# Eight slots instead of four for the fetched expert weights of the last stage

### What is the reference?

```python
# x: (128 graphs, 64 nodes, 128)
logits = mean(x, axis=1) @ Wr + br
weights = softmax(softmax(logits) * scale)       # per graph
top_w, top_i = top_k(weights, 2)                 # two of eight experts per graph
top_w = softmax(top_w)
h = gelu(x @ W1[e] + b1[e])                      # 128 -> 256
y = h @ W2[e] + b2[e]                            # 256 -> 128
out = layer_norm(sum of top_w * y + x) * gamma + beta
```

### What was edited?

Four more slots are laid into XN3, the memory that held the rows of the sorted blocks in an earlier stage. Even groups use slots 0 to 3, odd groups slots 4 to 7, so that the transfers and the copy for tile n wait for the second product of tile n - 8. The semaphores that count landed transfers become eight. Operations, their sizes and their order on every engine stay as they are.

```diff
         SLOT = [WEXP[:, 0:4, 0:2 * PIECE], WEXP[:, 4:8, 0:2 * PIECE]] + SLOT
+        SLOT += [XN3[:, i * 16:(i + 1) * 16, :].rearrange("p a b -> p (a b)").bitcast(F16).rearrange("p (k w) -> p k w", k=2 * TOPK) for i in range(4)]
+        SLOTS = 2 * PER
...
-        fetched = [sem(f"D_fetched_{t}") for t in range(PER)]
+        fetched = [sem(f"D_fetched_{t}") for t in range(2 * PER)]
...
                     for t in range(PER):
-                        reached(sp, DD["y"], g.tile(t) - 3)
+                        reached(sp, DD["y"], g.tile(t) - SLOTS + 1)
+                        slot = g.parity * PER + t
                         for k in range(FETCHED):
-                            sp.dma_start(SLOT[t][:, k], expert_weights(experts[k][t])).then_inc(fetched[t], 16)
+                            sp.dma_start(SLOT[slot][:, k], expert_weights(experts[k][t])).then_inc(fetched[slot], 16)
...
             def d_copy(g, t, e):
-                reached(dve, DD["y"], g.tile(t) - 3)
-                nc.vector.tensor_copy(SLOT[t][:, FETCHED], expert_weights(e)).then_inc(DD["copied"], 1)
+                reached(dve, DD["y"], g.tile(t) - SLOTS + 1)
+                nc.vector.tensor_copy(SLOT[g.parity * PER + t][:, FETCHED], expert_weights(e)).then_inc(DD["copied"], 1)
...
-                pe.wait_ge(fetched[t], (g.n + 1) * FETCHED * 16)
+                slot = g.parity * PER + t
+                pe.wait_ge(fetched[slot], (g.half + 1) * FETCHED * 16)
```

More of the change, by code:

```diff
@@ L305, in build @@
         SLOT = [WEXP[:, 0:4, 0:2 * PIECE], WEXP[:, 4:8, 0:2 * PIECE]] + SLOT
+        SLOT += [XN3[:, i * 16:(i + 1) * 16, :].rearrange("p a b -> p (a b)").bitcast(F16).rearrange("p (k w) -> p k w", k=2 * TOPK) for i in range(4)]
+        SLOTS = 2 * PER
+        assert len(SLOT) == SLOTS
         d = Carve(WORK[:, 2048:])
@@ L1667, in d_hidden @@
                     for c in range(FCH):
-                        w = [SLOT[t][:, k, i + c * P:i + (c + 1) * P] for i in W1_AT]
+                        w = [SLOT[slot][:, k, i + c * P:i + (c + 1) * P] for i in W1_AT]
                         last = product(PS[:, t % 2, (c * 2 * TOPK + k) * NODES:(c * 2 * TOPK + k + 1) * NODES], w, x, start=False, stop=(k == 2 * TOPK - 1 and c == FCH - 1))
@@ L1678, in d_out_product @@
                     for c in range(FCH):
-                        w = [SLOT[t][:, k, i + c * D:i + (c + 1) * D] for i in W2_AT]
+                        w = [SLOT[g.parity * PER + t][:, k, i + c * D:i + (c + 1) * D] for i in W2_AT]
                         last = product(PS[:, 2 + t % 2, k * NODES:(k + 1) * NODES], w, (D_GH[t][:, c, k], D_GL[t][:, c, k]), start=False, stop=(k == 2 * TOPK - 1 and c == FCH - 1))
```

### What does the profiler show before the change?

The page is one execution under the profiler, slowest core; times in us unless marked ns, Lnnn a source line. Parts: engine busy times, 40 slices in busy tenths (PEclk is TensorE's granted clock), DMA queues, the critical chain, the costliest instruction groups (busy, mean ns, idle before and its releaser), DMA issues. The chain is left out here.

```text
span 922.1 us, 24891 instructions
## 1 busy us (share of the span) xinstructions
PE 753.2 (82%) x8231; PEld 564.9 (61%) x8231; DVE 576.1 (62%) x1894; ACT 517.1 (56%) x1075; POOL 382.2 (41%) x408
## 2 busy tenths in 40 slices
PE   2899999996789999848999953788874888888882
PEld 1566666664456666625666632566763787888882
DVE  4788888876343433355555525899974465666662
ACT  2777777776454444427777723676752444445541
POOL 4665655653064454520000017877610043444444
PEclk9999999999697666859999975666655898999997
DMA  3811011100000000035767731111001767778881
GB/s 97 228 37 33 19 34 34 34 1 24 1 30 30 23 26 27 33 109 179 241 234 247 241 134 45 39 34 36 26 1 72 287 226 274 291 289 300 301 299 36
DMA packets 99701, 107.25 MB, mean 116 GB/s; under 512 B 18444, under 2 KB 63412, under 8 KB 99640
## 3 DMA queue, kind: packets, MB, share of 16 engines
q1 hardware_dynamic: 94576, 97.28, 31.0%
q0 software_dynamic: 4096, 8.40, 3.1%
q10 hardware_dynamic: 968, 0.79, 0.3%
HBM read 20.71 MB, written 14.16 MB: 38 GB/s over the span
## 5 line engine op out<-in xcount | busy, mean ns | idle before, releaser
L555 POOL TENSOR_TENSOR WORK<-WORK,NEGH 128x4 f32<-128x4 f32 (+1 forms) x144 | 116.1, 810 | 235.9 <-DVE WORK L958 161.2
L627 POOL DMA_INDIRECT WORK<-rows_out,POS x64 | 63.4, 991 | 164.1 <-DMA rows_out<-XN 146.6
L898 ACT ACTIVATE PS<-PS 128x512 f32<-128x512 f32 x64 | 37.9, 592 | 98.3 <-PE PS L1403 98.2
L1189 DVE TENSOR_TENSOR XN<-XN 128x512 f16<-128x512 f32 x72 | 49.9, 692 | 54.8 <-ACT XN L819 54.8
L1401 PE MATMUL PS<-WORK,FW1H 128*128 128x512 f16 x136 | 63.5, 467 | 16.9 <-ACT WORK L782 7.7
L1503 PE MATMUL PS<-SLOT,WORK 128*128 128x8 f32 x512 | 70.5, 278 | 3.2 <-ACT WORK L782 3.0
L613 POOL DMA_INDIRECT rows_in<-XN,POS x64 | 62.4, 975 | 25.3 <-issue 17.2
L1503 PEld LDWEIGHTS PS<-SLOT,WORK 128*128 128x128 f32 x512 | 69.0, 220 | 4.9 <-ACT WORK L782 4.7
L1654 PE MATMUL PS<-CHOSEN,EBIAS 128*128 (+1 forms) x192 | 44.6, 288 | 33.1 <-DMA WEXP<-WEXP 26.5
L765 ACT ACTIVATE WORK<-X,WORK 128x128 f32<-128x128 f32 x128 | 52.6, 489 | 32.4 <-DVE WORK L974 32.3
L1357 DVE TENSOR_TENSOR WORK<-PS,WORK 128x512 f16<-128x512 f32 x64 | 44.0, 688 | 39.5 <-ACT WORK L900 39.5
(11 more groups left out here) (291 smaller groups left out, 2744.9 us busy)
## 6 DMA issues: line engine op xcount, KB each, us to landing
WEXP<-WEXP SPq DMA_DIRECT2D x96, 256.0 KB, 2.4
WORK<-WEXP SPq DMA_DIRECT2D x72, 288.0 KB, 2.5
WORK<-WEXP SPq DMA_DIRECT2D x48, 256.0 KB, 2.5
SLOT<-WEXP SPq DMA_DIRECT2D x48, 256.0 KB, 2.4
XN<-rows_in SPq DMA_DIRECT2D x72, 64.0 KB, 1.8
rows_out<-XN SPq DMA_DIRECT2D x18, 256.0 KB, 2.9
X<-x SPq DMA_DIRECT2D x16, 256.0 KB, 2.8
out<-WORK SPq DMA_DIRECT2D x16, 256.0 KB, 2.5
```

The costliest lines, as they stand in the source:

```text
L555: nc.gpsimd.tensor_tensor(dst, src, NEGH[:, 0:k], ALU.pow).then_inc(s_out, 1)
L627: nc.gpsimd.indirect_dma_start(out=C_Y[g.parity][:, t], out_offset=None, in_=ROWS_OUT[:, :], in_offset=bass.IndirectOffsetOnAxis(ap=POS[:, ...
L1189: nc.vector.tensor_tensor(S_HL[q.parity][:, c], S_H[:, c], S_HH[q.parity][:, c], ALU.subtract).then_inc(S["h_lo"], 1)
```

### What were the times without the change?

| | |
|---|---|
| median of 3 runs | 929.73 us |
| profiled execution, its own time | 923.86 us |
| profiled execution, its span | 922.1 us |
| PE busy over the span | 753.2 us (82%) |
| DVE busy | 576.1 us (62%) |
| ACT busy | 517.1 us (56%) |
| POOL busy | 382.2 us (41%) |
| DMA, mean rate over the span | 116 GB/s |

### Faster or slower?

Faster: a run takes 1.2% less time than it did.

| | before | after |
|---|---|---|
| median of 14 runs each | 931.73 us | 915.75 us |
| lowest to highest | 920.39 to 938.2 us | 913.09 to 923.75 us |
| ratio, 95% interval | | 0.9875, 0.9836 to 0.9913 |
| span of the profiled execution | 922.1 us | 914.9 us |
| first transfer of the last stage issued at | 709.06 us | 718.27 us |

The kernel is faster, by 16.0 us between the medians; the ratio, which leaves out runs more than 1.5% above the fastest of their kernel, puts it nearer to 12 us, with an interval of 8 to 15. The two profiled spans differ by only 7.2 us, because the stages ahead of the change happened to take 9.2 us longer in the second. The program ahead of the last stage is the same in all kernels of this study, and in their profiles the stage begins anywhere between 708.0 and 719.05 us; so the last stage is compared by its own length, and that shrank by 16.4 us.

The account below looks back on a forecast made before the run. SyncE's chain of issues was to bound the last stage, with TensorE and the transfers fitting below its pace. Taking 17.5 us of slot waits off 929.7 us gave 912 us, range 903 to 922.

Parts of the forecast that it names:

- What comes off the path: In the last stage, SyncE's waiting for TensorE to free slots: at most 18.7 us, of which 17 to 18 kept.
- The new pace: In the last stage, SyncE's chain of issues becomes the limit, at about 10.6 to 10.8 us a group.
- The first groups: Early groups of the last stage, with the longest wait of 3.7 us, are bridged by more fetched tiles in store.
- No new wait: In the last stage, a little may come back as SyncE's wait for output of three groups earlier; no size given.
- The way to slower: In the last stage, more queued transfers lengthen six SyncE issues from 3.91 to 4.53 us: 20 us more, 931 us total.
- VectorE's copies: VectorE's copy in the last stage is not on the path; no size given.

### Why was the prediction right?

The main cause of the measured gain: with four slots, SyncE had to wait for TensorE's second product of four tiles earlier before it could issue the next tile's transfers, 18.7 us in the last stage. With eight slots that wait is zero. With the slots left in their new memory and only the wait set back to four tiles, the kernel took 931.61 us, the time before; with the wait set to five tiles it took 917.27 us, practically the 915.75 us of eight tiles.

- **What comes off the path.** The prediction took SyncE's waiting for slots as the whole of what could be won, at most 18.7 us, and kept 17 to 18. This was right in kind and somewhat too large: the medians differ by 16.0 us (931.73 to 915.75, where 912 was predicted), the last stage by 16.4 us in the two traces; the ratio of the two kernels, 0.9875, makes it nearer to 12 us. The waits had been 10.4 us in the first five groups of sixteen and 8.3 us in the others, and these stretches became 10.0 and 6.2 us shorter: what the prediction counted too high lies in the later groups.
- **The new pace.** It was predicted that SyncE's own issuing would become the limit, at 10.6 to 10.8 us a group of four tiles. It did, at 10.91 us; this is the term that was mis-sized. The 0.72 us between the third and the fourth tile's transfers of a settled group held only about 0.5 us of wait, as 0.22 us stayed from issue to issue, and the stretch in which SyncE stores output and loads the next expert numbers, 2.96 us before, took 2.98 and 3.13 us in turn. That SyncE is the limit is shown by its own waits, of which none is left before the last three groups, and by a kernel whose transfers moved half the columns: the DMA engines' share fell from 0.85 to 0.53 in the settled groups, and the time only to 913.86 us. TensorE, 91% busy after, is not far behind.
- **The first groups.** The prediction let the deeper store of fetched tiles bridge the early groups, where the longest slot wait of 3.7 us lay. That held: the first five groups of sixteen gave 10.0 of the 16.4 us. The prediction did not name what made TensorE slow there. A ring had closed: TensorE waited for weights, 2.3 and 3.1 us at two places, its granted clock fell to between 0.60 and 0.85 of full speed in 5 us windows of the trace, slow products gave the slots back late, and the next transfers started late. Set back to four tiles, the wait brought such dips back (0.68 and 0.72); at five and at eight tiles the clock was 1.00 in every window from 730 us to 895. The Trainium skill, "TensorE: Matmul & The Clock Gate", section "HAM oscillation — how this bites in real kernels", describes the same pattern, matmuls that run at the lower clock because TensorE waited for a transfer before them; these traces agree.
- **No new wait.** A small loss was allowed for SyncE running ahead and waiting for finished output. There was none: that wait is 19.0 us in three times at the very end, after 19.2 before.
- **The way to slower.** The feared lengthening of each issue, from 3.91 to 4.53 us for six, with more transfers in the queue, shows in the first groups, as before the change (4.72 us at 738.54 in the trace after); from the sixth group on six take 3.8 to 3.9 us.
- **VectorE's copies.** They were held to be off the path, and nothing speaks against it: in the traces before and after no instruction waits for them, and with copies into the new memory but SyncE's old wait the time was that of before.

### What carries over to other kernels?

When an engine that issues transfers waits for a buffer only briefly, try one step of slack before several: here the settled waits of about 0.5 us were far below a tile's step of 2.7 us, and a wait of five tiles instead of four, in a kernel with eight slots, brought everything that eight brought. Once the wait is gone the pace is the issuing engine's own instructions, here twelve issues of about 0.65 us and 3 us between groups, and deeper buffers (196.7 and 196.6 us for the stage at five and eight tiles) or half the bytes (194.3 us) do little for it. Compare the changed stage by its own length: the stages ahead of it varied by 11 us between profiles of the same program.

### What did the runs show of the hardware beyond what was expected?

- **A second issuing engine slows the first a little.** With the output's store issued by ScalarE, SyncE's issues beside it took 0.3 us longer (2.11 instead of 1.78 us for three), and a group became only 0.29 us shorter without a store that had cost SyncE 0.39 us to issue and some time around it. Whether the issue or the bytes of the store do this is not shown. The Trainium skill, "DMA: Bandwidth & Descriptors", section "Issuing engines are not separate DMA queues", says that issuing from several engines saves only the initiating sequencer's time; this run agrees, and the saving was partly taken back.
- **The cost of an issue did not depend on the bytes.** In the settled groups three transfers of 256 KB took SyncE 1.78 to 1.80 us to issue, and three of 128 KB 1.77 to 1.79 us.
- **The clock's dips cost time on top of the idle time before them.** Before the change the window from 765 to 770 us was busy throughout and held 72 matmuls at a granted clock of 0.60; after it, busy windows at 1.00 held up to 130 in those groups. By an estimate from these counts that window lost about 2.2 us (58 of 130 in 5 us), after 3.1 us of idle time in the window before it.
